# The second layer's cell and feed-forward as one program, scheduled by groups of four tiles

## The diff under test

`mlstm` and `feed_forward` become one function with one block per engine. Tiles go in four groups of four. There are 37 steps; the cell works on one tile in steps 0-7, 12-15 and 20-23, the feed-forward's up-projection on one tile in steps 8-11, 16-19 and 24-31, and later stages of a tile follow some steps behind. Each engine issues its share of every step in one fixed order. The gates are computed per group, and the experts' results are added per group. The values are centred per head before the experts' loop (on VectorE; the plain copy was on ScalarE), so the cell's output has mean zero and the extra column of `v1` goes. The three shifted copies become one buffer with 66 columns per sequence, whose ends are zero; each tap reads it at another offset, one matmul per sequence of 64 tokens. Decays, scores, weighted values, transposed h and the down-projection have one PSUM bank each (the last shares its bank with the transposes of x). The rounded h is transposed in f32, and the rounding constant is subtracted on ScalarE when it leaves PSUM. Multiplication by the deviation and scale of the head norm goes to GpSimd. ScalarE's table sets are loaded by hand at the changes between cell and feed-forward. The output leaves in six stores instead of four. Below is the core of the diff; of rewritten functions mostly the new lines are shown.

```diff
-VC1 = DH + 2
+VC1 = DH + 1
...
-        mlstm(nc, b)
-        clear_semaphores(nc, b)
-        feed_forward(nc, b)
+        cell_and_feed_forward(nc, b)
...
-            act.wait_ge(s.made, MADE_LAYER1)
-            for b2 in range(2):
-                r = slice(S * b2, S * b2 + S)
-                act.activation(b.v1[r, :, :, b2, 0:DH], b.ctx_tok[r, :, :].rearrange("p t (h d) -> p t h d", h=H1), ACT.Copy)
...
+                prep(dve.tensor_scalar_mul(v_sum[:, :, :], v_sum[:, :, :], 1.0 / DH))
+            def centred_values():
                 for b2 in range(2):
                     r = slice(S * b2, S * b2 + S)
-                    prep(dve.tensor_scalar_mul(b.v1[r, :, :, b2, DH + 1], v_sum[r, :, :], -1.0 / DH))
+                    prep(dve.tensor_tensor(b.v1[r, :, :, b2, 0:DH], b.ctx_tok[r, :, :].rearrange("p t (h d) -> p t h d", h=H1),
+                                           v_sum[r, :, :].unsqueeze(3).to_broadcast([S, T, H1, DH]), ALU.subtract))
...
             ternary_weights()
+            centred_values()
...
+def cell_and_feed_forward(nc, b):
+    G = 4
+    CELL_AT = (0, 4, 12, 20)
+    FFN_AT = (8, 16, 24, 28)
+    GATES_AT = (-1, 0, 5, 13)
+    STEPS = 32 + 5
+    PREP_BANK = (3, 6, 3, 3)
+    cell = {CELL_AT[g] + i: G * g + i for g in range(GROUPS) for i in range(G)}
+    ffn = {FFN_AT[g] + i: G * g + i for g in range(GROUPS) for i in range(G)}
+    pair = {n: t // 2 for n, t in cell.items() if t % 2}
+    gates = {n: g for g, n in enumerate(GATES_AT) if g}
...
+            def weigh(p):
+                r = slice(2 * p, 2 * p + 2)
+                pool.wait_ge(s.h_copy, 4 * p + 4)
+                ge(pool, s.x_cell, p - 1)
+                pool.tensor_tensor(scaled[:, p % 2, :, :, :], hv[:, r, :, 0:DH],
+                                   b.row[:, :].rearrange("p (h d) -> p h d", h=H1).unsqueeze(1).to_broadcast([P, 2, H1, DH]),
+                                   ALU.mult).then_inc(s.scaled, 1)
+            def deviations(p):
+                r = slice(2 * p, 2 * p + 2)
+                pool.wait_ge(s.w, p + 1)
+                pool.tensor_tensor(inv[:, r, :], w[:, r, :], half_c[:, 0:2 * H1].rearrange("p (t h) -> p t h", h=H1),
+                                   ALU.pow).then_inc(s.inv, 1)
+                pool.wait_ge(s.inv, p + 1)
+                pool.wait_ge(s.scaled, p + 1)
+                pool.tensor_tensor(scaled[:, p % 2, :, :, :], scaled[:, p % 2, :, :, :],
+                                   inv[:, r, :].unsqueeze(3).to_broadcast([P, 2, H1, DH]), ALU.mult).then_inc(s.delta, 1)
...
+            def square(p):
+                act.wait_ge(s.h_copy, 4 * p + 4)
+                ge(act, s.w, p - 1)
+                act.activation(sq[:, p % 2, :, :, :], hv[:, 2 * p:2 * p + 2, :, 0:DH], ACT.Square).then_inc(s.sq, 1)
+            def padded(p):
+                act.wait_ge(s.xqT_mm, p + 1)
...
+                act.activation(xs[:, 4 * p:4 * p + 4, 1:S + 1], bank[7][:, 256:512].rearrange("p (n q) -> p n q", q=S),
+                               ACT.Copy).then_inc(s.xs_copy, 1)
...
+            def h_transposed(t):
+                act.wait_ge(s.hT_mm, t + 1)
+                ge(act, s.dn_mm, t - 1)
+                act.activation(hT[:, t % 2, :], bank[6][:, :], ACT.Identity, bias=minus_round[:, 0:1]).then_inc(s.hT_copy, 1)
...
+            normalised(0)
+            x_transposed(0)
+            log_forget(0)
+            normalised(1)
+            x_transposed(1)
+            for n in range(STEPS):
+                if n in cell and n - 1 not in cell and n > 0:
+                    tables(6)
+                if n in ffn and n - 1 not in ffn:
+                    tables(18)
+                if n - 7 in pair:
+                    padded(pair[n - 7])
+                if n in cell:
+                    decays(cell[n])
+                if n in gates:
+                    log_forget(gates[n])
+                if n - 1 in CELL_AT:
+                    lowest(CELL_AT.index(n - 1))
+                if n in ffn:
+                    silu(ffn[n])
+                if n - 2 in cell:
+                    to_tokens(cell[n - 2])
+                if n - 2 in pair:
+                    square(pair[n - 2])
+                if n - 2 in ffn:
+                    h_transposed(ffn[n - 2])
+                if n - 5 in pair:
+                    normalised2(pair[n - 5])
+                if n + 3 in gates and gates[n + 3] >= 2:
+                    normalised(gates[n + 3])
+                if n + 1 in gates and gates[n + 1] >= 2:
+                    x_transposed(gates[n + 1])
...
             def decays_scores(t):
+                pe.wait_ge(s.rows_A, t // G + 1)
+                pe.wait_ge(s.qm, H1 * (t // G) + H1)
+                ge(pe, s.decay, t)
                 if t == 0:
+                    pe.wait_ge(s.w_copy, 2)
+                o = bank[0][:, 0:H1 * S]
+                pe.matmul(o, b.pick[:, t, :, :].rearrange("p b q -> p (b q)"), rows_A[:, (t // G) % 2, :, :].rearrange("p h q -> p (h q)"),
+                          start=True, stop=False)
                 pe.matmul(o.rearrange("p (h q) -> p h q", h=H1), b.ident_bf[:, :], b.unseen[:, :].unsqueeze(1).to_broadcast([P, H1, S]),
                           start=False, stop=True).then_inc(s.D_mm, 1)
+                ge(pe, s.C, t)
                 for b2 in range(2):
                     c = P * t + S * b2
+                    mm = pe.matmul(bank[1][S * b2:S * b2 + S, 0:H1 * S].rearrange("p (h q) -> p h q", h=H1), ctxT[:, c:c + S],
                                    qm[:, :, c:c + S], start=True, stop=True)
                 mm.then_inc(s.qk_mm, 1)
...
+            def transpose_xq(p):
+                pe.wait_ge(s.xq, p + 1)
+                ge(pe, s.x_new, downs)
...
+                for i in range(2):
+                    mm = pe.transpose(bank[7][:, 256 + P * i:256 + P * i + P], xn2[:, p % 4, i, :], ident[:, :])
+                mm.then_inc(s.xqT_mm, 1)
+            def up(t):
...
+                pe.wait_ge(s.xs_copy, t // 2 + 1)
+                ge(pe, s.silu, t - 1)
+                for tap in range(TAPS):
+                    for b2 in range(2):
+                        pe.matmul(bank[4 + t % 2][S * b2:S * b2 + S, :], xs[:, 2 * t + b2, tap:tap + S], w1T[:, tap, :], start=tap == 0, stop=False)
+                for b2 in range(2):
+                    mm = pe.matmul(bank[4 + t % 2][S * b2:S * b2 + S, :], b.ones_bf[:, 0:S], b.b3[:, :], start=False, stop=True)
+                mm.then_inc(s.up_mm, 1)
+            def transpose_h(t):
+                pe.wait_ge(s.h_grid, t + 1)
+                ge(pe, s.hT_copy, t)
...
+                for c in range(NC):
+                    mm = pe.transpose(bank[6][:, P * c:P * c + P], grid[:, t % 3, P * c:P * c + P], ident[:, :])
+                mm.then_inc(s.hT_mm, 1)
+            def down(t):
+                pe.wait_ge(s.hT_copy, t + 1)
+                ge(pe, s.x_new, t)
+                ge(pe, s.xs_copy, heads)
+                for c in range(NC):
+                    mm = pe.matmul(bank[7][:, 0:D], hT[:, t % 2, P * c:P * c + P], w2T[:, c, :], start=c == 0, stop=c == NC - 1)
+                mm.then_inc(s.dn_mm, 1)
...
+            for n in range(STEPS):
+                if n - 7 in pair:
+                    transpose_xq(pair[n - 7])
+                    heads += 1
+                if n in cell:
+                    decays_scores(cell[n])
+                if n in ffn:
+                    up(ffn[n])
+                if n - 2 in cell:
+                    weighted_values(cell[n - 2])
+                if n - 2 in ffn:
+                    transpose_h(ffn[n - 2])
+                if n - 3 in ffn:
+                    down(ffn[n - 3])
+                    downs += 1
+                if n + 2 in gates and gates[n + 2] >= 2:
+                    transpose_x(gates[n + 2])
+                if n + 1 in gates and gates[n + 1] >= 2:
+                    preacts(gates[n + 1])
+                if n - 1 in gates:
+                    forgets(gates[n - 1])
+                if n - 2 in gates:
+                    transpose_a(gates[n - 2])
+                if n - 3 in gates:
+                    transpose_A(gates[n - 3])
...
+            def denominators(p):
+                r = slice(2 * p, 2 * p + 2)
+                dve.wait_ge(s.h_copy, 4 * p + 4)
+                dve.wait_ge(s.floor_eps, 2 * p // G + 1)
                 total = hv[:, r, :, DH]
+                dve.scalar_tensor_tensor(den[:, r, :], total, -1.0, total, ALU.mult, ALU.max).then_inc(s.d_steps, 1)
+                dve.wait_ge(s.d_steps, 4 * p + 1)
+                dve.scalar_tensor_tensor(den[:, r, :], den[:, r, :], EPS1, floor[:, 2 * H1 * p:2 * H1 * p + 2 * H1].rearrange("p (t h) -> p t h", h=H1),
+                                         ALU.add, ALU.max).then_inc(s.d_steps, 1)
+                dve.wait_ge(s.d_steps, 4 * p + 2)
+                dve.scalar_tensor_tensor(den[:, r, :], den[:, r, :], EPS1, den[:, r, :], ALU.mult, ALU.mult).then_inc(s.d_steps, 1)
```

(152 more changed lines are left out.)

512 lines of the change are left out of this document (188 added, 324 removed).

## What the kernel has to compute

```python
x = x + tanh(g_xattn[1]) * L1_xattn(layernorm(x), ctx, ctx, ...)   # the cell, 4 heads of 32
x = x + tanh(g_ffn[1]) * L1_ffn(layernorm(x), w1, conv_w, conv_b, w2)
...
# the cell, for each sequence and head
cs = cumsum(log_sigmoid(fgate))
log_D = where(causal, cs[:, None] - cs[None, :], -inf) + igate
m = max(log_D, axis=-1)
C = (q @ k.T) / sqrt(dh) * exp(log_D - m)
h = (C / (maximum(abs(sum(C)), exp(-m)) + 1e-6)) @ v
out = (h - mean(h)) * rsqrt(var(h) + 1e-6) * scale     # per head
...
# the feed-forward; act_quant rounds each token to 127 steps of its largest magnitude
h = act_quant(x) @ weight_quant(w1).T                  # 128 -> 512
h = silu(depthwise_conv1d(h, conv_w, padding=1) + conv_b)   # 3 taps along the sequence
return act_quant(h) @ weight_quant(w2).T               # 512 -> 128
```

## Baseline

| | us |
|---|---|
| time, median of 3 runs (435.87 to 441.4) | 436.78 |
| span of the profiled execution | 434.7 |
| PE busy | 320.7 (74%) |
| DVE busy | 305.3 (70%) |
| ACT busy | 216.4 (50%) |
| POOL busy | 215.1 (49%) |
| first DVE work of `mlstm` starts at | 288.48 |
| first decay matmul of its loop at | 315.70 |
| first instruction of `feed_forward` at | 359.12 |
| first up-projection at | 370.74 |
| last residual at | 431.60 |

### Profiler output for the unedited kernel

One profiled execution on the slowest core, in us unless ns is written; L12 is line 12 of the kernel. 1 busy time (PEld: TensorE's weight loads), 2 busy tenths in 40 slices (PEclk: granted clock), 3 DMA queues, 4 the chain that ended last, 5 costly groups with the idle time before them and its releaser, 6 DMA issues. The chain is left out here.

```text
span 434.7 us, 7701 instructions
## 1 busy us (share of the span) xinstructions
PE 320.7 (74%) x2421; PEld 234.0 (54%) x2421; DVE 305.3 (70%) x870; ACT 216.4 (50%) x565; POOL 215.1 (49%) x267
## 2 busy tenths in 40 slices
PE   4668897787862999407999999605599804889994
PEld 3345465554541578406999999504556603444552
DVE  3589999997897994702666666349425868887786
ACT  2778977877440445003555556305668806422220
POOL 5266878766753477760566767516004776000000
PEclk9889999998995699756999999955589956899998
DMA  9999400000000011119000110070000000000001
GB/s 163 284 337 239 87 2 2 1 2 2 2 2 0 1 45 56 49 49 239 30 31 31 34 31 32 16 193 1 0 2 3 0 0 2 2 2 24 1 25 50
DMA packets 38403, 22.50 MB, mean 52 GB/s; under 512 B 8738, under 2 KB 36042, under 8 KB 38362
## 3 DMA queue, kind: packets, MB, share of 16 engines
q1 hardware_dynamic: 35658, 17.57, 17.0%
q0 software_dynamic: 2272, 4.24, 3.0%
q10 hardware_dynamic: 432, 0.20, 0.2%
HBM read 14.12 MB, written 8.33 MB: 52 GB/s over the span
## 5 line engine op out<-in xcount | busy, mean ns | idle before, releaser
L922 ACT ACTIVATE hs<-bank,w_now 128x128 f32<-128x128 f32 x156 | 44.6, 368 | 61.2 <-PE bank L993 61.2
L896 POOL DMA_INDIRECT tokens_y<-xs,to_i x39 | 50.6, 1297 | 36.4 <-issue 19.1
L348 POOL TENSOR_TENSOR pr<-sc,smx 128x512 f32<-128x512 f32 x32 | 33.4, 1045 | 29.4 <-DVE smx L683 29.4
L1619 PE MATMUL bank<-f_w1T,f_xs 128*128 128x512 f32 x96 | 45.9, 616 | 1.8 <-ACT f_xs L1575 1.8
L551 PE MATMUL bank<-k,q 128*128 128x512 f32 x64 | 37.5, 672 | 11.4 <-ACT k L422 9.6
L993 PE MATMUL bank<-xsT,w_now 128*128 128x128 f32 x312 | 45.0, 289 | 0.5 <-DVE xsT L1161 0.5
L1156 DVE TENSOR_SCALAR w_now<-w_all 128x1156 f32 x39 | 29.9, 767 | 20.3 <-DVE xs L1167 19.3
L1003 PE MATMUL bank<-w_now,hs 128*128 128x128 f32 x312 | 41.3, 275 | 0.3 <-ACT hs L922 0.3
L993 PEld LDWEIGHTS bank<-xsT,w_now 128*128 128x128 f32 x312 | 39.5, 198 | 3.4 <-DVE xsT L1161 1.7
L889 POOL DMA_INDIRECT slots_x<-x2n,slot_i x32 | 33.5, 1048 | 14.6 <-issue 9.4
L1003 PEld LDWEIGHTS bank<-w_now,hs 128*128 128x128 f32 x312 | 38.0, 192 | 0.5 <-ACT hs L922 0.5
(11 more groups left out here) (290 smaller groups left out, 739.7 us busy)
## 6 DMA issues: line engine op xcount, KB each, us to landing
slots_x<-empty SPq DMA_DIRECT2D x3, 845.0 KB, 12.7
xs<-slots_x SPq DMA_DIRECT2D x3, 780.0 KB, 8.6
w_all<-in_L_ffn_Wfc SPq DMA_DIRECT2D x8, 256.0 KB, 6.1
w_all<-in_L_ffn_Wproj SPq DMA_DIRECT2D x8, 256.0 KB, 5.9
X<-in_x SPq DMA_DIRECT2D x4, 256.0 KB, 4.2
ctx_tok<-in_ctx SPq DMA_DIRECT2D x4, 256.0 KB, 4.7
mask_i<-in_mask_BxSxS_ik SPq DMA_DIRECT2D x2, 512.0 KB, 7.0
xT<-tokens_y SPq DMA_DIRECT2D x4, 256.0 KB, 4.6
```

Source lines behind the costliest of these rows:

```text
L348: pool.tensor_tensor(pr[:, u % 2, bi, :, :], sc[:, bi, :, :], smx[:, bi, :].unsqueeze(2).to_broadcast([P, NJ, S]), ALU.subtract).then_inc( ...
L896: pool.indirect_dma_start(b.tokens_y, bass.IndirectOffsetOnAxis(ap=to_i[:, j:j + 1], axis=0), xs[:, j, 0:D], None, bounds_check=2 * TOK - ...
L922: mm = act.activation(hs[:, j % 2, c, :], bank[2 + j % 2][:, P * c:P * c + P], ACT.Gelu_apprx_tanh, bias=w_now[:, j % 3, W_B + c:W_B + c + 1])
L1619: pe.matmul(bank[t % 2][:, :], xs[:, tap, P * t:P * t + P], w1T[:, tap, :], start=tap == 0, stop=False)
```

## Expected

TensorE was taken to set the time only inside the two loops, with the other half's work filling the gaps around them. Cell loop start 308 + 106 at 85% busy + 5 for last chain and store gave 419 us, range 404 to 434.

## On the chip

Run time went up by 5.6%.

The kernel became slower: 462.96 us (median of 4 runs, 461.58 to 463.25) against 436.47 us (4 runs, 435.87 to 441.4). The ratio is 1.0556, with a 95% interval of 1.0489 to 1.0622. Ratios here count only the fast executions of a kernel, those less than 1.5% above its fastest one. The span of the profiled execution grew from 434.7 to 459.8 us, by 25.1.

The account below looks back on a forecast made before the run.

Parts of the forecast that it names:

- Where the cell loop starts: Head of the layer: the cell loop starts near 308 us instead of 316, with only one group's gates ahead of it.
- Half-width matmuls cost nothing: Convolution: twelve half-width matmuls per tile instead of six full ones cost nothing; four half-width took 0.65 us, two full 0.70.
- Transposes in f32 add 3 us: TensorE: transposes in f32 instead of bf16 add an estimated 3 us.
- TensorE 85% busy on 90 us of work, 106 us in all: From the cell loop's start: about 90 us of TensorE work remain, at 85% busy, giving 106 us.
- 5 us for the tail: End of the kernel: 5 us for the last tile's chain and the store.
- the four stretches that the prediction drew on: TensorE work: 12.61 us in 28 ahead, 29.44 in the cell's 30, 5.71 in 25 between, 51.29 in the feed-forward's 53.
- a single bank for the scores: Cell step: matmul 0.70 us, mask 0.27 and exponentials 0.93 can't overlap, so over 2 us a step instead of 1.79.
- VectorE, too, was to lose some 25 of its 107 us: VectorE in the stretch: of 107 us of work some 25 us go.
- the strongest way to the slower side: 37 steps: in-order queues couple engines, single banks and GpSimd waits make 3.7 us a step, ending near 445 us; slower 0.09.
- The parts at 1.2 GHz shrink: TensorE from 288 us on: parts at a granted clock of 0.50 and 0.64 shrink to about 10 us, leaving 96 of 103.6.
- the expected 4%: Whole kernel: 419 us, 18 us (4%) less; chance of faster 0.77.

## Review

### Why the prediction was wrong

The prediction was 419 us, 4% faster; the kernel took 462.96 us against 436.47, 6% slower.

**The main cause** is the distance between stages in the merged schedule. The stages of a pair of tiles (denominators on VectorE, power and product on GpSimd, residual and statistics on VectorE, norm on ScalarE, rounding on VectorE, transposes on TensorE) stand one step apart, and each engine issues its share in a fixed order, so nearly each handover becomes a wait, and a wait of one engine holds up all that stands behind it. With the same operations and the later stages one to three steps further back the kernel took 442.05 us instead of 462.96, which is about 20 of the 26 us lost. That schedule also moved the order of the blocks. A run whose blocks were moved alone, with the cell's 16 tiles first and the stages still one step apart, took 468.93 us; over five steps with the same tiles in both it needed 30.3 us, the one with the stages apart 16.5. TensorE's idle time before the transposes of x fell from 17.8 to 3.3 us with it, and VectorE's waits for GpSimd's product from 10.8 us to none. Two rivals explain less: a product in place of GpSimd's power left the time at 458.86 us, and matmuls that filled four of TensorE's gaps left it at 462.3.

**Where the cell loop starts: right in the head, 2 us late in all.** It was put near 308 us instead of 316. The first decay matmul came at 310.16 us instead of 315.70. The head of the layer became 8.4 us shorter, as forecast; the layer itself began 2.9 us later, which wasn't in the sum. Why is open: variants of the merged part, with the same code ahead of it, began between 291.4 and 298.2 us. The centred values cost VectorE 4.61 us ahead of the experts' loop.

**Half-width matmuls cost nothing: right.** In the trace, where each f32 matmul shows as two records, twelve half-width ones take 2.79 to 2.80 us in an unstalled step, six full ones took 2.79. The Trainium skill, "TensorE: Matmul & The Clock Gate", in "The mechanism" under "Part 3: Packing small matmuls", says that matmuls at different tile positions of the array run at the same time; this trace agrees.

**Transposes in f32 add 3 us: a little low.** No row stood behind the 3. The 64 transposes of h took 10.4 to 10.9 us instead of 6.2, so 4.2 to 4.7.

**TensorE 85% busy on 90 us of work, 106 us in all: this is the step that failed.** With 5 us for the tail that made 111 us from the first decays on; they took 149.64. TensorE was busy for 113.60 us of it (76%) and idle for 36.0. So 23.6 of the missing 38.6 us are work above the 90 us, and 15.0 are idle time above the 21 that the sum allowed.

The work was too small in every schedule: with the stages apart it was still 106.36 us. The 90 us were reached by letting the slow parts of 18.3 us shrink to 10 and leaving some 9 us to the head. (The kernel before has 103.65 us of TensorE work from 288.48 us on; the four stretches that the prediction drew on add up to 99.05, and 103.6 less 18.3 plus 10 is 95.3, not 96.) The head did not get faster: its 10.91 us still ran at a granted clock of 0.50, and 7.2 us of the gates' matmuls only moved behind it. Behind it the up-projection took 5.2 us more than before, the decays 2.1 and the scores 2.4, at the lower clock, and the transposes of h 4.7.

Of the idle time, the reason given for the 85%, a single bank for the scores that stretches a cell step to over 2 us, was the wrong one: TensorE waited 0.3 us in all ahead of decays and scores, and an unstalled cell step takes 1.90 us, against 1.79 before (two decay matmuls start at 331.48 and 333.38, with the mask and scores between them):

```profile
331.48 0.68 PE L1520 MATMUL bank<-m_rows_A,pick 128*128 128x256 f32 x2
331.99 0.27 PE L1522 MATMUL bank<-unseen,ident_bf 128*128 128x256 bf16 x1
332.20 0.65 PE L1527 MATMUL bank<-w_all,ctxT 128*64 128x256 f32 x4
333.38 0.67 PE L1520 MATMUL bank<-m_rows_A,pick 128*128 128x256 f32 x2
```

What it left out was the handover. 37 steps took 4.0 us on average. (VectorE, too, was to lose some 25 of its 107 us; it lost 14.7, from 106.8 to 92.1.) The prediction named this very mechanism as the strongest way to the slower side, at 3.7 us a step and an end near 445 us; its direction was right, its size too small and its chance, 0.09, far too low. Its single banks hardly took part, and GpSimd was one link of the chain.

**The parts at 1.2 GHz shrink: wrong as well.** The gaps moved, and with them the low clock. A feed-forward tile's twelve matmuls took 5.19 us behind one gap and 2.80 in the next step:

```profile
345.66 5.19 PE L1556 MATMUL bank<-f_w1T,f_xs 128*64 128x512 f32 x12 [0.56 <-ACT f_xs L1421]
351.67 2.80 PE L1556 MATMUL bank<-f_w1T,f_xs 128*64 128x512 f32 x12
```

All 192 of them took 51.1 us, but 46.5 with the stages apart. The clock follows the waits. Where other matmuls filled a gap down to 0.81 us the twelve behind it took 2.79 us instead of 5.04; the time stayed at 462.3 us, so the low clock is a consequence here and not the cause.

**What the change is worth without the waits: parity.** The best schedule tried, with stages apart and the transposes of x behind the decays, took 441.46 us, ratio 1.0050 (0.9999 to 1.0100), so the expected 4% did not appear there either. With 18.0 us TensorE was idle for less time there than in the kernel before (27.7), so what is left is mostly busy time, 108.56 us against 91.34. Three things can be read. A steady feed-forward step with no wait takes 3.75 us (426.60 to 430.35 in the run with the cell first) instead of 3.30, 7.2 us more over 16 tiles, of which the f32 transposes are 0.27 per step. For the other 0.18 the transposes and the next up-projection each start 0.09 us later behind the matmuls before them; TensorE counts as busy throughout, and no run tried the cause.

```profile
426.60 2.79 PE L1556 MATMUL bank<-f_w1T,f_xs 128*64 128x512 f32 x12
429.54 0.66 PE L1567 MATMUL bank<-ident,f_grid 128*128 128x128 f32 x4
430.35 2.79 PE L1556 MATMUL bank<-f_w1T,f_xs 128*64 128x512 f32 x12
```

The first eight cell steps remain slow. They took 34.2 us (310.16 to 344.40), where eight took 14.9 before (315.71 to 330.60); with the stages apart it is 31.5 us (310.44 to 341.89), so the distance is not what makes them slow. They start as far from each other as without it (310.44, 312.98, 319.40, 323.04, 327.70, 331.75, 333.76, 337.54 us). The second of these gaps, 6.4 us, holds VectorE's `queries` and `combine` of the groups to come (1.67 and 3.2 us), which stand in its order between two tiles' weights. That these two explain it is argued from the trace; no run moved them. And in the best schedule the single banks do show: TensorE waits 3.9 us for VectorE to read the scores and 1.3 us for ScalarE to read the decays before it can write the next ones.

The Trainium skill, "Perfetto Trace Analysis", section "Optimization Strategy", says that where the most-contended engine changes over time, interleaving the regimes may improve performance. The runs here don't bear it out for this kernel: 462.96 us with stages one step apart and 441.46 at best, against 436.47 and 440.29 before in the same sessions; filling the 25 us between the loops only made up for what was lost elsewhere.

### What to carry to other kernels

A merged schedule on in-order engines is priced by its handovers, not by the sum of busy times. For each chain that crosses engines, write down in which step each stage stands, and compare the step's length with the time from the first stage's end to the next one's start; if a stage is due one step later and shares its engine with other work, count a wait, and move it one or two steps on before anything else is tuned. Gaps that are filled on paper can come back as short ones everywhere, and on TensorE some are paid a second time by the matmuls behind them. Check the work term as well: work that ran at the lower clock does not speed up merely because it has moved.

### What the hardware showed that wasn't expected

- After gaps of 3.54 and 2.99 us TensorE's next twelve matmuls ran at the 1.2 GHz level (5.19 and 5.04 us instead of 2.80, at a granted clock of 0.53 and 0.55). With 2.3 us of other matmuls in these gaps they ran at full speed where 0.81 us was left empty (2.79 us, granted clock 1.00) and not where 1.28 us was (5.23 us, 0.53). These are few places in single executions; no threshold is read from them.
- The lower clock can come late. After a gap of 2.98 us at 400.7 us of the merged kernel the next decays still took 0.60 us, and the ones behind them, 2.6 us later and without a gap between, 1.16 us.
- GpSimd's power grows with its few columns, 0.72, 1.09 and 1.66 us for 2, 4 and 8 of 128 partitions, while the two products of 256 columns took 0.63 and 0.70 us on average. Columns: busy us, mean ns | idle time before it.

```profile
L1339 POOL TENSOR_TENSOR f_rs<-f_ve,half_c 128x2 f32<-128x2 f32 x8 | 5.8, 724 | 0.7
L1308 POOL TENSOR_TENSOR m_rs<-m_ve,half_c 128x4 f32<-128x4 f32 x4 | 4.4, 1091 | 0.3
L1327 POOL TENSOR_TENSOR m_inv<-m_w,half_c 128x8 f32<-128x8 f32 x8 | 13.3, 1657 | 9.3 <-DVE m_w L1710 9.3
```
